# Padding rows of the expert slots gather the token of their own row's number

**Profiler page.** The page is one execution under the profiler, slowest core; times in us unless marked ns, Lnnn a source line. Parts: engine busy times, 40 slices in busy tenths (PEclk is TensorE's granted clock), DMA queues, the critical chain, the costliest instruction groups (busy, mean ns, idle before and its releaser), DMA issues.

```text
span 635.0 us, 12345 instructions; the slowest of 8 cores (617.5 to 635.0 us)
## 1 busy us (share of the span) xinstructions
PE 594.5 (94%) x3624; PEld 305.8 (48%) x3686; DVE 410.4 (65%) x469; ACT 387.6 (61%) x504; POOL 187.5 (30%) x279
## 2 busy tenths in 40 slices
PE   1799999999999999789999999997989999999997
PEld 1765444444444444345555555553545554555543
DVE  3683687886999985903333333334688787887873
ACT  2464676849666675833555333332588888888853
POOL 4376222221131132012222222210245535243322
PEclk9999999999999999989999999997989999999999
DMA  8989999999999999858898753595499999998846
GB/s 181 288 270 179 173 195 205 215 197 198 196 187 188 201 185 175 215 134 225 269 272 258 204 164 122 164 103 129 138 294 293 330 308 320 260 285 235 266 126 200
DMA packets 72382, 135.68 MB, mean 214 GB/s; under 512 B 7232, under 2 KB 30016, under 8 KB 72320
## 3 DMA queue, kind: packets, MB, share of 16 engines
q0 software_dynamic: 23888, 54.88, 49.9%
q1 hardware_dynamic: 48432, 80.00, 38.2%
HBM read 112.66 MB, written 39.58 MB: 240 GB/s over the span
## 4 chain that ended last, share of the span: by engine, by line
PE 66%; DMA 13%; DVE 7%; issue 5%; ACT 4%; DVEq 3%; POOL 2%; ACTq 0%; POOLq 0%; SPq 0%
PE PA L1123 20%; PE PZ L1194 16%; PE PA L939 8%; PE PZ L962 7%; DMA XST<-xnd,IDX 6%; DVE ACC L1475 4%; DMA sxd<-SXF 4%; DMA WZ<-wz 3%; PE PT L1100 3%; PE PT L1091 2%; PE PT L1179 2%; PE PT L1166 2%; PE PT L1168 2%; PE PA L1148 2%; DVEq L1474 1%
## 5 line engine op out<-in xcount | busy, mean ns | idle before, releaser
L1475 DVE SCALAR_TENSOR_TENSOR ACC<-XB,CF,ACC 128x1024 f32<-128x1024 bf16 x108 | 137.5, 1283 | 39.5 <-ACT ACC L1290 33.4
L1123 PE MATMUL PA<-WE,XTT 128*128 x604 | 140.4, 384 | 2.6 <-issue 1.6
L939 PE MATMUL PA<-XN,WT 128*128 128x512 bf16 x562 | 128.8, 379 | 2.2 <-ACT ACC L1290 1.4
L1698 DVE TENSOR_SCALAR YST<-PA,WSL 128x1024 bf16<-128x1024 f32 x39 | 50.1, 1284 | 120.2 <-PE PA L1123 108.9
L1194 PE MATMUL PZ<-WOUT,GTT 128*128 128x512 bf16 x492 | 117.7, 379 | 2.2 <-DVE XC L1771 1.2
L962 PE MATMUL PZ<-WZ,XN 128*128 128x512 bf16 x474 | 112.6, 383 | 1.0 <-ACT ZST L1308 0.5
L1373 ACT COPY XTT<-PT 128x1024 bf16<-128x1024 bf16 x39 | 39.5, 1012 | 95.2 <-PE PT L1100 95.2
L1123 PEld LDWEIGHTS PA<-WE,XTT 128*128 128x128 bf16 x624 | 60.2, 99 | 68.0 <-issue 4.7
L939 PEld LDWEIGHTS PA<-XN,WT 128*128 128x128 bf16 x576 | 56.1, 98 | 68.7 <-issue 2.6
L1194 PEld LDWEIGHTS PZ<-WOUT,GTT 128*128 128x128 bf16 x512 | 48.9, 98 | 56.3 <-issue 2.7
L962 PEld LDWEIGHTS PZ<-WZ,XN 128*128 128x128 bf16 x480 | 46.4, 99 | 55.9 <-issue 3.7
(11 more groups left out here) (156 smaller groups left out, 697.5 us busy)
## 6 DMA issues: line engine op xcount, KB each, us to landing
WE<-we POOLq DMA_DIRECT2D x64, 256.0 KB
ysd<-YST SPq DMA_DIRECT2D x39, 256.0 KB
XR<-x SPq DMA_DIRECT2D x16, 512.0 KB, 21.4
sxd<-SXF SPq DMA_DIRECT2D x32, 256.0 KB, 17.2
WOS<-wo SPq DMA_DIRECT2D x16, 512.0 KB
XF<-sxd SPq DMA_DIRECT2D x32, 256.0 KB
SZ<-szd SPq DMA_DIRECT2D x16, 512.0 KB
XC<-x SPq DMA_DIRECT2D x16, 512.0 KB
```

The source lines that it names most:

```text
L939: li = e.matmul(PA[:, (n % 2) * 1024 + j * 512: (n % 2) * 1024 + (j + 1) * 512], WT[b][:, k * 128:(k + 1) * 128], XN[:, k * L + half * D + ...
L1123: li = e.matmul(PA[:, (s % 2) * 1024 + j * 512: (s % 2) * 1024 + (j + 1) * 512], XTT[s % 2][:, k * 128:(k + 1) * 128], WE[k][:, bass.ds(fi ...
L1475: li = e.scalar_tensor_tensor(ACC[b][:], XB[b][:, 4 - t:1028 - t], CF[:, C_CW + ft * 4 + t:C_CW + ft * 4 + t + 1], ACC[b][:], ALU.mult, AL ...
L1698: e.tensor_scalar(YST[s % 2][:], PA[:, (s % 2) * 1024:(s % 2 + 1) * 1024], WSL[:, s:s + 1], None, ALU.mult).then_inc(e_ev, 1)
```

**Old kernel.**

| | us |
|---|---|
| time, median of 3 runs | 633.88 (632.56 to 636.19) |
| span of the profiled execution (slowest core, core 2) | 635.0 |
| spans of the other cores | 617.5 to 632.1 |
| PE busy | 594.5 (94%) |
| DVE busy | 410.4 (65%) |
| ACT busy | 387.6 (61%) |
| POOL busy | 187.5 (30%) |
| 16 DMA engines, both data queues | 49.9% + 38.2% of the span |

**Task.**

```
xn  = layernorm(x)                                    # per token
out = x + mamba2_block(xn) + moe(xn)

def moe(xn):                                          # 8 experts, top 2
    logits = xn @ gate_w.T
    w, sel = top_k(logits, 2);  w = softmax(w)
    w_full = zeros(n, 8).at[arange(n), sel].add(w)
    expert_out[t, e] = xn[t] @ expert_w[e].T
    out[t] = sum_e w_full[t, e] * expert_out[t, e]
```

**Patch.** The padding rows are those whose weight is 0. For them the row's own number (0 to 127, the constant `IOTP`) takes the place of token 0: `IDF += (IOTP - IDF) * (WSL == 0)`. This adds four operations on 128x40 values to VectorE, once in the kernel, between the weights and the cast to `IDX`. Nothing else is changed.

```diff
@@ ids_out @@
                 e.tensor_tensor(WSL[:], WSL[:], ps[:, 120:160], ALU.add)
                 e.drain()
-                e.tensor_copy(IDX[:], IDF[:]).then_inc(ids_ev, 1)
                 e.tensor_tensor(WSL[:], WSL[:], ps[:, 160:200], ALU.add
                                 ).then_inc(ids_ev, 1)
+                own = CMP[:, 0:40]
+                pad = CMP[:, 40:80]
+                e.tensor_scalar(own, IDF[:], CF[:, C_IOTP:C_IOTP + 1], -1.0,
+                                ALU.subtract, ALU.mult)
+                e.drain()
+                e.tensor_scalar(pad, WSL[:], 0.0, None, ALU.is_equal)
+                e.drain()
+                e.tensor_tensor(own, own, pad, ALU.mult)
+                e.drain()
+                e.tensor_tensor(IDF[:], IDF[:], own, ALU.add)
+                e.drain()
+                e.tensor_copy(IDX[:], IDF[:]).then_inc(ids_ev, 1)
```

**Forecast.** TensorE was taken to bound the kernel (94% busy); on core 2, 4.3 us of idle time and 2.3 us of lower clock, together 6.6 us, took 635.0 to 628.4. It predicted 628.3 us, range 625.0 to 632.0.

**Effect.** New time over old: 0.9945, so faster.

| | before | after |
|---|---|---|
| median of 20 runs each | 632.58 us (627.68 to 736.45) | 629.41 us (624.58 to 736.97) |
| ratio after / before | | 0.9945, 95% interval 0.9923 to 0.9966 |
| span of the profiled execution | 635.0 us (core 2) | 627.8 us (core 6) |

Faster by 0.55%: on the 633.88 us of the first runs that is 3.5 us (2.2 to 4.9). The medians leave out nothing; the ratio leaves out the executions in which one die ran at a lower clock, such as the two near 736 us.

The account below looks back on a forecast made before the run.

Parts of the forecast that it names:

- What bounds the kernel, and where the change acts: Whole kernel: TensorE bounds it, 94% busy; slots run without a gap except before the first slot and near 430 us.
- That a core's 128 reads of one row are what makes its gather slow: Last slots, near 430 us: a padding-only gather takes 13.7 us because it reads one 2 KB row 128 times.
- That a gather of 128 different rows lands well within two slot periods (8 us): Last slots: with 128 different rows the gather lands well under about 8 us, and TensorE's wait goes.
- That padding in earlier slots costs nothing that shows, and that the added instructions do not either: Earlier slots' padding costs DMA time that hides; four VectorE operations at 224 us, under 1 us, cost nothing that shows.
- The way to the other side: Late gather is slow from transfers around it, not its one address; wait stays, 634.5 us; within 0.5% had chance 0.14.
- That the gain reaches the end of each core: Behind the slots: everything is TensorE's own work, so the gain reaches the end on cores 2, 0 and a third.
- The sum: Core 2, last slots: 4.3 us idle plus 2.3 us from the lower clock, together 6.6 us; 635.0 becomes 628.4.

**Why the prediction was right in direction and too large in size.**

**The main cause.** The last slots (37 and 38 on every core, up to 35 to 38 on some) are padding alone, the cores reach them at about the same time, and in the kernel before all cores gathered the same row number again and again. Those gathers took 9.8 to 13.3 us on cores 0 to 3 for the last slot but one, where spread ones take 3.5 to 5.1; TensorE stood idle for it, from 1.3 us on core 1 to 4.3 us on core 2 between 425 and 435 us, and on core 2 its granted clock fell after it, to the lower of its two levels (0.50 from 434 to 438 us), so that 15 matmuls took 5.76 us where 16 take 3.45. With the padding spread in slots 35 to 38 alone the kernel had the whole gain (ratio 0.9945, 0.9914 to 0.9975); with it spread in slots 0 to 34 alone it had none (0.9996, 0.9961 to 1.0031).

**What bounds the kernel, and where the change acts.** The forecast named TensorE, with two gaps: one before the first slot that stays and one near 430 us that goes. So it came: from 410 to 440 us TensorE was idle on core 2 for 4.5 us before the change and for 0.2 us after it.

**That a core's 128 reads of one row are what makes its gather slow.** This step was incomplete. With token 0 repeated on core 2 alone, its gather of slot 37 took 7.5 us, which is more than the 5.1 us of a spread one and too little to make TensorE wait; the kernel had a ratio of 0.9930 (0.9899 to 0.9961) to the kernel before. With a different repeated token on each core it took 4.4 to 7.6 us and the ratio was 0.9942. With one number on all cores it was slow, for token 777 as for token 0 (9.5 to 12.0 us on cores 0 to 3), though for 777 the ratio was 0.9979 (0.9951 to 1.0007), between the two sides; with cores 0 to 3 at token 0 and the others spread it was slow on those four alone (8.5 to 11.4 us), and the ratio was 1.0000. The same numbers on all cores without a repeated one, as in the kernel after, were fast (3.5 to 5.1 us). So the wait takes both: one row repeated, and the same row number on several cores at once. Each core has its own copy of the tokens, so equal numbers are different rows of memory; what equal offsets share was not found out.

The Trainium skill, "HBM Reference", section "Latency", gives 0.2 us for an access on average and 2 us at high load. The trace agrees in kind, for whole packets of 4 KB: on core 2 in the kernel before, half of the packets of the gathers took 159 ns or less, and the longest 2772 ns, at 423.5 us. That core moved 79 GB/s from 420 to 425 us; from 300 to 350 us it moved 264 GB/s, and the packets of its gathers there took 195 to 482 ns on average. So the bytes that this core moved are not what made them slow. The same page, section "Specifications (TRN2)", says that the two cores of a pair share an HBM domain. When core 2 alone repeated its row, the gather of core 3, which spread its own, took 6.2 us, against 3.4 to 4.8 us on the other six cores, which is what a shared domain would do if cores 2 and 3 are such a pair; it is one execution, and repeating on one pair alone was not tried.

**That a gather of 128 different rows lands well within two slot periods (8 us).** Right: 3.5 to 5.1 us for slot 37.

**That padding in earlier slots costs nothing that shows, and that the added instructions do not either.** Right as far as the runs can tell: the kernel that spread slots 0 to 34 alone and ran all of the new instructions had a ratio of 0.9996 (0.9961 to 1.0031), which holds the two together.

**The way to the other side.** It had the wait come from the transfers around the late gather and not from its address. It fell: with the transfers around it unchanged and only the index of the padding rows in slots 35 to 38 another, the wait was gone on all cores.

**That the gain reaches the end of each core.** Nothing speaks against it. In the kernel before, TensorE was idle from 410 to 440 us for 3.0 us on the mean of cores 0 to 3 and for 0.3 us on that of cores 4 to 7 (1.1 us in the kernel that spread slots 0 to 34 alone). With slots 35 to 38 spread, the mean span of cores 0 to 3 fell from 624.3 to 621.0 us, by 3.3, and that of cores 4 to 7 from 622.0 to 620.4 us, by 1.6 (31 executions of the kernel before and 11 of the changed one, on the same chip).

**The sum.** This step was mis-sized. It took 4.3 us of idle time and 2.3 us of lower clock, together 6.6 us, from core 2 of one profiled execution, as what the kernel would gain. Both terms are real: the kernel that spread slots 0 to 34 alone showed core 2 idle for 3.7 us and then 15 matmuls in 6.10 us in place of 3.45 for 16 (15 would take 3.2, so the second term was a little larger than the difference to 16 makes it). What failed is to take them for the gain of the slowest core. The time is that of the slowest of eight cores, and which core that is differs from run to run: in the 31 executions it was one of cores 0 to 3 in 25, and core 2 in 5. The mean span of the slowest core went from 627.7 to 624.8 us, by 2.9. The forecast looked at the three slowest cores of one execution, all on one die, and not at the four of the other die.

Some of the closeness of the number is luck. The sum ends at a span, 628.4 us, and the forecast gave it as the time, though in every execution whose cores are listed the time is 1.5 to 1.7 us above the longest span; with that added it would have been 630.0 us. Three executions before the change had a median of 633.88 us and twenty had 632.58 us. From 633.88 us the forecast of 628.3 is a gain of 5.6 us, and measured were 3.5 us (2.2 to 4.9). The gain of 0.55% is just past the 0.5% for which the forecast gave a chance of 0.83, and its interval (0.34 to 0.77%) holds both sides of that bound.

What sets the rest is the gap before the first slot. Its gather seems to wait behind other transfers: on core 2 before the change the gather of slot 1 landed 22 us after its issue, though its packets took only 159 ns on average. The gap differs by core and by run, with or without the change. In the profiled execution before, core 2 idled for 55.00 - 49.16 = 5.8 us from 245 to 300 us and cores 6 and 7 not at all; after the change cores 4, 6 and 7 idled for 5.3, 4.1 and 4.3 us, and they became the slowest with 626.2, 627.8 and 626.8 us. The two rows of the busy-time view, core 2 before and core 6 after:

```profile
245.00:300.00 55.00, 49.16 (x249) 23.41 (x252) 22.83 (x19) 28.43 (x39) 9.13 (x10) 0.94 0.82 191
```

```profile
245.00:300.00 55.00, 50.91 (x262) 24.18 (x260) 22.99 (x20) 28.34 (x40) 9.11 (x10) 0.94 0.83 196
```

So core 2's 635.0 us held two gaps at once, both the largest of any core in that execution, and only one of them was the padding's.

**What to carry to other kernels.**

Filler indices of a gather are real reads: give them different rows, above all where whole tiles are filler and all cores reach them together. To judge such a gather, look at the duration of its packets on every core and at what the other cores read at that moment, since a core that repeats a row alone may show no wait at all (7.5 us for the gather, and TensorE never waited). And when a wait is read off the slowest core of one execution, ask how often that core is the slowest and how much the next ones, on both dies, would give back, before the whole wait is put into the sum.

**What was not expected of the hardware.**

- Eight cores that each repeat one row, each with a row number of its own, gather a slot in 4.4 to 5.9 us on seven cores and in 7.6 us on the one with row 0, against 3.5 to 5.1 us for 128 different rows; the same eight with one common number need up to 12 or 13 us, though their rows lie in eight separate copies.
- The cost grows with the run of such slots: on core 2, 6.2, 9.4, 13.3 and 13.7 us for four in a row. A new gather is issued every 4 us, before the last one has landed, which is a likely reason; no run here separates it from the other cores' reaching their own padding. A single padding slot in the middle, with 125 equal rows, took 6.9 us.
- Gaps of nearly the same size did not cost the same clock. In the kernel before, core 2 was idle for 4.3 us between 425 and 435 us and its granted clock read 0.81 from 430 to 435 us and 0.51 in the 5 us behind; core 0 was idle for 3.9 us and read 1.00 throughout.
